# Row normalization on GpSimd with (add, mult), a bias row added by DMA, and the shared expert's first layer issued ahead of its second

## The edit

`end_norm` computes (x + (-mean)) * rstd instead of (x - mean) * rstd; ScalarE writes the negated mean with one more small activation per tile. `out_ln_b` is added to the stream by 16 accumulating DMAs of GpSimd's queue, each a broadcast row onto 128 partitions, and the 16 VectorE adds go. `hsh` gets four chunk buffers; `shared1(2)` stands ahead of the row-map matmuls, `shared1(3)` ahead of the gate transposes, then `shared2` of all chunks, with the transposes of the first expert tile ahead of the last chunk.

```diff
     def end_rstd(a, st, q, lt):
...
+        a.activation(endneg[:, lt:lt + 1], lnmv[:, lt, 0:1], AF.Copy,
+                     scale=-1.0)
...
     def end_norm(v, st, q, lt):
...
-        v.tensor_scalar(xrow(st, lt), stream[:, lt, :], lnmv[:, lt, 0:1],
-                        endrstd[:, lt:lt + 1], op0=Alu.subtract, op1=Alu.mult
+        v.tensor_scalar(xrow(st, lt), stream[:, lt, :], endneg[:, lt:lt + 1],
+                        endrstd[:, lt:lt + 1], op0=Alu.add, op1=Alu.mult
                         ).then_inc(sm["ln_norm"], 1)
...
     def gpsimd_attn_b(e):
...
-        e.dma_start(outb_b, OutLnB.broadcast_to([128, D])
-                    ).then_inc(sm["d_outln"], 16)
+        for lt in range(NLT):
+            e.wait_ge(sm["ln_norm"], 33 + lt)
+            e.dma_start(stream[:, lt, :], OutLnB.broadcast_to([128, D]),
+                        accum_op=Alu.add).then_inc(sm["d_outb"], 16)
...
     def tensor_ffn(e, f):
...
         shared1(1)
+        shared1(2)
...
         mm.then_inc(sm["f_map"], 1)
+        shared1(3)
         e.wait_ge(sm["f_gb"], f + 1)
...
-        shared2(0)
-        shared2(1)
-        for lc in range(2, 4):
-            shared1(lc)
+        for lc in range(3):
             shared2(lc)
         e.wait_ge(sm["f_sgelu"], (f + 1) * 16)
+        rows(0)
+        shared2(3)
         e.wait_ge(sm["f_sres"], (f + 1) * 16)
-        rows(0)
...
     def scalar_ffn(e, f):
...
-                if lc >= 2:
-                    e.wait_ge(sm["f_sw2"], f * 16 + (lc - 2) * 4 + 4)
-                e.activation(hsh[:, lc % 2, m, :], psA[:, ts(m, 512)],
+                if f == 0 and lc == 2:
+                    e.wait_ge(sm["d_xn"], XN_ROWS[0])
+                e.activation(hsh[:, lc, m, :], psA[:, ts(m, 512)],
...
     def vector_ffn(e, f):
...
+        for lt in range(12):
+            shared(lt)
         rows(0)
+        for lt in range(12, NLT):
+            shared(lt)
...
     def vector_attn_b(e):
...
-                if t == 3 and 8 <= g < 8 + NLT:
-
-                    o = stream[:, g - 8, :]
-                    e.wait_ge(sm["d_outln"], 32)
-                    e.tensor_tensor(o, o, outb_b, Alu.add
-                                    ).then_inc(sm["b_rb"], 1)
```

More of the change, by code:

```diff
@@ L109, in build_nc @@
         "b_otr",
-        "b_proj", "b_qev", "b_qk", "b_rb", "b_rec", "b_res",
+        "b_proj", "b_qev", "b_qk", "b_rec", "b_res",
         "b_rstd", "b_sumsq", "b_var", "b_vev", "b_vlog",
@@ L113, in build_nc @@
         "d_cast", "d_const", "d_eb0",
-        "d_ffn_cast", "d_out", "d_outln",
+        "d_ffn_cast", "d_out", "d_outln", "d_outb",
         "d_pbw1", "d_tbl", "d_wkv", "d_wo", "d_wq",
@@ L186, in build_nc @@
     Ra = sbuf("Ra", [128, 2, 64], F32)
-    endlog, endrstd, endshift = (Sa[:, 0, ts(i, 16)] for i in range(3))
+    endlog, endrstd, endneg = (Sa[:, 0, ts(i, 16)] for i in range(3))
     bqk = sbuf("bqk", [128, 9], F32)
@@ L268, in build_nc @@
     xtok = cb(arA, 0, [16, 1024])
-    hsh = cb(arA, 16384, [2, 4, 512])
+    hsh = cb(arA, 16384, [4, 4, 512])
     ws1 = cb(arB, 0, [4, 8, 128])
@@ L330, in build_nc @@
     outg_b = cb(arC, 0, [1024])
-    outb_b = cb(arC, 1024, [1024])
     kT = cb(arC, 2048, [2048])
@@ L1055, in shared2 @@
                     for hc in range(4):
-                        e.matmul(o, hsh[:, lc % 2, hc, ts(lt % 4)],
+                        e.matmul(o, hsh[:, lc, hc, ts(lt % 4)],
                                  ws2[:, hc, ts(dc, 512)],
@@ L1845, in vector_ffn, with shared @@
                       ).then_inc(sm["f_gext"], 1)
-        for lt in range(NLT):
+        def shared(lt):
             e.wait_ge(sm["f_sw2"], f * 16 + lt + 1)
@@ L1990, in vector_attn_b @@
                     output(COPY_AT[r])
-                if t == 3 and 8 <= g < 8 + NLT:
-                    o = stream[:, g - 8, :]
-                    e.wait_ge(sm["d_outln"], 32)
-                    e.tensor_tensor(o, o, outb_b, Alu.add
-                                    ).then_inc(sm["b_rb"], 1)
         normalize(NGEN - 1)
         output(NGEN - 1)
-        e.wait_ge(sm["d_outln"], 32)
+        e.wait_ge(sm["d_outln"], 16)
+        e.wait_ge(sm["d_outb"], NLT * 16)
         def variance(lt):
@@ L2025, in vector_attn_b @@
             e.wait_ge(sm["b_rstd"], lt + 1)
-            e.wait_ge(sm["b_rb"], lt + 1)
             e.scalar_tensor_tensor(stream[:, lt, :], yw, onrm[:, lt, 2:3],
```

## What the kernel has to compute

```python
x = x + attn_a(layernorm(x))      # 16 heads; only the softmax diagonal scales v
x = x + ffn(layernorm(x))
x = x + attn_b(layernorm(x))      # 16 query heads, one k/v head, causal, position table
x = x + ffn(layernorm(x))

def attn_b(x):
    ...
    return layernorm(out @ Wo, out_ln_g, out_ln_b)   # * g + b

def ffn(x):                        # 8 experts, top 2, hidden 512
    scores = sigmoid(x @ gate_W) * route_scale
    w = top-2 scores, normalized to sum 1
    expert_out = sum over the token's two experts e of
                 w_e * (gelu(x @ W1[e] + b1[e]) @ W2[e] + b2[e])
    shared = gelu(x @ Ws1 + bs1) @ Ws2 + bs2
    return expert_out + shared
```

## The kernel as it stood

| what | us |
|---|---|
| median of 3 runs | 2085.84 |
| range | 2080.75 to 2086.53 |
| the profiled execution's own time | 2093.69 |
| its span, slowest core | 2092.1 |
| spans of the other cores | 2034.3 to 2088.1 |
| busy PE / DVE / ACT / POOL | 1574.5 / 1240.6 / 1104.3 / 479.7 |

### Profiler output for the unedited kernel

One profiled execution on the slowest core, in us unless ns is written; L12 is line 12 of the kernel. 1 busy time (PEld: TensorE's weight loads), 2 busy tenths in 40 slices (PEclk: granted clock), 3 DMA queues, 4 the chain that ended last, 5 costly groups with the idle time before them and its releaser, 6 DMA issues.

```text
span 2092.1 us, 35397 instructions; the slowest of 8 cores (2034.3 to 2092.1 us)
## 1 busy us (share of the span) xinstructions
PE 1574.5 (75%) x11659; PEld 744.4 (36%) x11659; DVE 1240.6 (59%) x1797; ACT 1104.3 (53%) x1845; POOL 479.7 (23%) x411
## 2 busy tenths in 40 slices
PE   4775898899888966888882787877777659788820
PEld 1332222222222233255561344444443323555510
DVE  1664688888887665433336847787776653333335
ACT  3664899999999723012121227798995521111200
POOL 1000000000000074146552200000004630445551
PEclk9997888898888976899996999799999869998965
DMA  8012444433446311278976415111210121676779
GB/s 197 20 16 41 75 61 66 61 51 56 56 71 74 36 66 56 67 229 268 296 247 204 147 56 112 52 62 72 82 42 27 71 87 37 223 241 222 242 257 308
DMA packets 83201, 243.32 MB, mean 116 GB/s; under 512 B 25648, under 2 KB 30256, under 8 KB 74834
## 3 DMA queue, kind: packets, MB, share of 16 engines
q0 software_dynamic: 47648, 143.28, 29.4%
q1 hardware_dynamic: 33074, 89.38, 12.4%
q10 hardware_dynamic: 2304, 8.39, 1.0%
HBM read 321.76 MB, written 76.62 MB: 190 GB/s over the span
## 4 chain that ended last, share of the span: by engine, by line
PE 48%; issue 16%; ACT 14%; DVE 8%; DMA 6%; POOL 5%; another core or an unknown queue 1%; ACTq 0%; SPq 0%; DVEq 0%; POOLq 0%
PE psB L934 7%; ACT arC L1471 6%; PE psB L1095 6%; PE psA L1081 5%; ACT arD L1402 4%; PE psA L978 4%; PE psB L1056 3%; PE psA L1159 3%; POOL arA L558 3%; DMA xnT<-w_b,widx 2%; PE psA L1042 2%; PE psA L882 2%; PE psB L949 2%; PE psB L978 2%; DMA xnT<-ys,arC 2%
## 5 line engine op out<-in xcount | busy, mean ns | idle before, releaser
L1471 ACT ACTIVATE arC<-psA 128x1024 bf16<-128x1024 f32 (+1 forms) x320 | 264.8, 906 | 41.3 <-PE psA L1229 23.3
L1435 ACT ACTIVATE arA<-psA,b1all 128x128 bf16<-128x128 f32 x312 | 89.2, 368 | 349.8 <-PE psA L1081 168.2
L1869 DVE COPY arA<-psB 128x1024 f32<-128x1024 f32 x78 | 95.5, 1225 | 245.7 <-PE psB L1095 173.7
L934 PE MATMUL psB<-xnT,arC 128*128 128x512 bf16 x768 | 234.1, 398 | 7.2 <-DVE arA L1664 6.1
L1983 DVE TENSOR_TENSOR arD<-arC,arA 128x1024 bf16<-128x1024 bf16 (+1 forms) x320 | 189.6, 608 | 77.3 <-ACT arC L1471 63.1
L1402 ACT ACTIVATE arD<-psA 128x1024 bf16<-128x1024 f32 x171 | 214.6, 1255 | 31.3 <-PE psA L982 31.2
L558 POOL TENSOR_SCALAR arA<-stream,lnmv,Sa 128x1024 bf16<-128x1024 f32 x24 | 100.3, 4188 | 450.0 <-ACT Sa L552 450.0
L1686 DVE TENSOR_REDUCE Sa<-arC 128x1 f32<-128x1024 f32 x128 | 156.0, 1219 | 67.2 <-ACT arC L1408 65.7
L978 PE MATMUL psA<-arA 64*128 64x512 bf16 x342 | 143.7, 421 | 32.3 <-ACT arD L1402 17.9
L1686 DVE TENSOR_REDUCE Sa<-xn_tok 128x1 f32<-128x1024 f32 x128 | 155.9, 1218 | 15.4 <-ACT xn_tok L1408 10.7
L1229 PE MATMUL psA<-arA,arC 64*128 64x512 bf16 (+3 forms) x640 | 121.8, 372 | 38.8 <-ACT arC L1471 33.6
(11 more groups left out here) (346 smaller groups left out, 3086.4 us busy)
## 6 DMA issues: line engine op xcount, KB each, us to landing
ys<-arA SPq DMA_DIRECT2D x78, 512.0 KB
w_b<-W_t POOLq DMA_DIRECT2D x16, 1024.0 KB, 19.3
stream<-x SPq DMA_DIRECT2D x16, 512.0 KB, 12.8
arA<-tbl SPq DMA_DIRECT2D x8, 1024.0 KB, 5.7
out<-stream ACTq DMA_DIRECT2D x16, 512.0 KB
arC<-w_inT_t POOLq DMA_DIRECT2D x24, 256.0 KB, 3.8
xn<-arA SPq DMA_DIRECT2D x24, 256.0 KB, 2.0
arA<-tbl SPq DMA_DIRECT2D x8, 768.0 KB, 4.1
```

Source lines behind the costliest of these rows:

```text
L934: mm = e.matmul(ps, wring[:, j % 6, kk, :], xnT[:, kk, ts(lsub, 512)], start=(kk == 0), stop=(kk == 7))
L1471: e.activation(ering[:, r % 3, :, a:512], sbank(n)[:, :, a:512], AF.Exp, bias=-CSTAB, scale=0.125).then_inc(sm["b_exp"], 1)
```

## Expected

It took TensorE's waits for GpSimd's normalization, the FFN routing and VectorE's products as the limit. 30 us from the FFNs, 27 from normalization and 5 from attention made 62 us, so 2024 us, between 1990 and 2056.

## On the chip

Run time went down by 3.9%.

| | before | after |
|---|---|---|
| median, us | 2086.19 (2080.75 to 2112.8, 4 runs) | 2001.45 (2001.02 to 2007.34, 4 runs) |
| ratio | | 0.9609, 95% interval 0.958 to 0.9637 |
| span of the slowest core in the profile | 2092.1 (core 1) | 2000.3 (core 3) |
| busy PE / DVE / ACT / POOL in it | 1574.5 / 1240.6 / 1104.3 / 479.7 | 1526.4 / 1233.1 / 1103.9 / 399.8 |

The kernel became 3.9% faster. Executions and dies that ran disturbed, at a lower clock than their neighbours, are left out of the ratios throughout, and stages are read from undisturbed dies.

The account below looks back on a forecast made before the run.

Parts of the forecast that it names:

- the three sources: Both FFNs' routing, counted at 30 us; GpSimd's normalization in the tails, 27 us; VectorE's additions in the second attention, 5 us.
- the new order in the FFNs: Both FFNs: late first-layer chunks moved into the routing; about 18 us per FFN, 36 for both, counted as 30.
- the two late first-layer chunks: FFN routing: these chunks, 14.1 us, move into its gaps and fill about 11.3 us of them.
- the clock would stay up: FFN second layer: work without a gap keeps the clock up, about seven blocks at 0.89 us less each, 6 us.
- the routing would slip by 2 us: FFN routing: its end comes 2 us later, since map and transposes queue behind the inserted chunks.
- the expert tiles might wait for weights: Expert tiles after the FFN reorder: they may then wait for weights, so 30 us are counted instead of 36.
- The wait for the first expert tile: FFN, TensorE's wait for the first expert tile: 1 us, expected to go.
- GpSimd's addition: Normalization in both tails: a 4.19 us row takes about half the time, chance two in three; 27 us at full.
- The second tail's term: Second projection tail: TensorE loses most of its 29.9 us of waits for GpSimd's normalization, say 22 us.
- the first tail's: First projection tail, where normalization rows follow without a pause: 8 us before VectorE sets the pace.
- The score loop: Second attention: TensorE waits 15.9 us for VectorE's products; taking 16 adds off VectorE gives 5 us.
- The way to slower that the forecast named: Accumulating DMAs delay table loads, negation lengthens the tail loop, normalization unchanged, expert stage waits for weights: 2097 us; slower 0.03.

## Looking back

### Why the prediction was right, and where its sizes were off

The forecast was 2024 us, between 1990 and 2056; measured were 2001.45, a gain of 85 us where 62 were forecast. The direction and each of the three sources were right, and each was undersized. How the two smaller ones work was only partly seen: in both, a part of the gain is TensorE's granted clock, which the forecast counted in the FFNs alone.

**The main cause is the new order in the FFNs, 36 to 40 us.** The forecast said that the two late first-layer chunks would fill the routing's gaps, that the clock would stay up, and that the routing would slip by 2 us. The first and the last happened, and the second for the most part: with the old order alone put back, the shared expert takes 62 to 66 us per FFN instead of 44 to 46, and the routing is 1 to 3 us shorter. As a whole that kernel took 0.976 of the time of the kernel before, where the whole change took 0.961. On core 1 of the two compared profiles the two stages together fell by 17.2 and 18.6 us, on core 0 by 19.6 and 20.8. Two steps of the sum were off. It worked out 36 us and then counted 30, since the expert tiles might wait for weights and give some back; they did not, as the first expert stage took 229 to 249 us after and 232 to 257 before. And it sized the clock at 6 us per FFN, from seven blocks of the second layer (four matmuls each) at the lower level; the trace of before has three and most of a fourth. These four took 9.0 us against 5.2 at the full level, bias matmuls included, and two took 4.2 against 2.6 after, so the clock gave 2 us there, and 4 in the second FFN, where all blocks of after ran at the full level. The chunks themselves (14.1 us) and their gelu waits (2.2 us) carry most of the rest. The wait for the first expert tile, counted at 1 us, did not go: it was 1.6 us before and is 1.7 after in the first FFN.

**GpSimd's addition, 29 us, was 27 in the forecast**, under the condition, put at two in three, that a row gets cheaper by half. It got cheaper by more than two thirds, from 3.78 us in the first tail and 4.4 to 4.5 in most of the second to 1.19, and with the subtraction alone put back it took 3.78 and 4.4 again. That it would be cheaper was a bet at these odds, without a row that showed it. With (add, mult) alone in the kernel before, the kernel took 0.985 of its time, 32 us (21 to 42). The tails fell by 11.0 and 17.7 us, and not by more, since GpSimd no longer sets their pace. In the second tail TensorE's waits for GpSimd fell from 29.9 to 4.4 us, but those for ScalarE's copies rose from 6.5 to 20.9, so that only 11.1 us of waits went; the other 6.6 us are TensorE's busy time, 79.9 us before and 73.3 after for the same matmuls, at a granted clock of 0.84 and 0.90. The timeline of VectorE in the second tail of the changed kernel, core 1 (start us, us, instruction):

```profile
1551.75 1.28 DVE L2029 SCALAR_TENSOR_TENSOR stream<-arD,lnb,stream 128x1024 f32<-128x1024 f32 x1
1553.13 0.69 DVE L537 BATCH_NORM_STATS2 bnst<-stream 128x6 f32<-128x512 f32 x1
1553.74 0.68 DVE L538 BATCH_NORM_STATS2 bnst<-stream 128x6 f32<-128x512 f32 x1
1554.53 0.21 DVE L541 BATCH_NORM_AGGREGATE lnmv<-bnst 128x2 f32<-128x12 f32 x1
...
1555.83 0.96 DVE L2007 TENSOR_TENSOR lnb<-lnb 128x1 f32<-128x1 f32 x1
1556.90 0.16 DVE L2010 SCALAR_TENSOR_TENSOR lnb<-lnb 128x1 f32<-128x1 f32 x1
1557.07 1.28 DVE L2029 SCALAR_TENSOR_TENSOR stream<-arD,lnb,stream 128x1024 f32<-128x1024 f32 x1
```

One row takes 5.32 us (1551.75 to 1557.07) and VectorE is at work nearly all of it, 0.8 us because the product of two single columns (L2007) takes 0.96 us beside GpSimd instead of 0.16; with the subtraction two rows took 13.8 us. The second tail's term was 22 us and measured 17.7, the first tail's 8 and measured 11.0.

**The score loop was the worst-sized step: 5 us forecast, 13 to 16 measured on six of eight cores.** The forecast took TensorE's 15.9 us of waits for VectorE's products and counted on 5 of them. This is the step whose mechanism was wrong. Those waits fell by more, from 17.0 us with the additions to 4.5 without, but the waits for ScalarE's exponentials grew by 10.6 us in the same stretch, and all of TensorE's waits in the loop added up to 66.9 us before and 66.5 after on core 1. What went is busy time, 247.5 us before and 234.0 after for the same matmuls, as the mean granted clock of the loop rose from 0.92 to 0.98. That the additions held the clock down is shown by the pair of kernels that differ in them alone: 0.67 in the 10 us after the first of them, 1.00 in the same stretch without. On cores 4 to 7 of both the loop took 312 to 316 us with them and 301 to 302 with neither them nor the DMAs. By what steps an addition on VectorE brings TensorE's clock down, no run shows.

**The way to slower that the forecast named did act, on two cores of eight in the profile of the changed kernel.** It said that the accumulating DMAs would hold up the table loads. The DMA issues of the changed kernel, core 3, 1120 to 1330 us (KB each, median us to landing):

```profile
stream<-out_ln_b POOLq DMA_DIRECT2D x16, 512.0 KB, 58.1
arA<-tbl SPq DMA_DIRECT2D x8, 512.0 KB, 23.1
```

The same of the kernel before, core 3, 1150 to 1360 us:

```profile
arA<-tbl SPq DMA_DIRECT2D x8, 512.0 KB, 4.1
```

A table load that landed in 4.1 us takes 23.1. On core 5 of the changed kernel it took 13.6 us and cost nothing, since loads are issued ahead. VectorE's waits for tables in the loop, core 3 of the changed kernel:

```profile
DVE arD L1991 <- DMA arA<-tbl: 21.1, 5, 9.2
```

against 6.5 to 6.8 us on six of the eight cores, and 6.4 to 6.8 us on all eight of the kernel before. The two cores with more, 2 and 3 (18.7 and 21.1), are those whose loop takes 308.6 and 310.5 us instead of 301 to 303. Core 3 is the slowest in this profile, so there 7 to 9 us of the gain were given back, and the additions' removal gained about 4 us net on it. On another chip, on cores 4 to 7, the loop took 301 to 310 us in two kernels with the DMAs (one with the old order, one with the old subtraction) and 301 to 302 with neither DMAs nor additions, longest where the waits for tables were longest.

**Not explained:** the last stage, expert tiles and combine, shortened by 4.5 to 25 us on cores 0 to 3 of the two compared profiles and changed by -2 to +3 us on the other four. The other chips show no such effect: with the normalization alone, with both other parts of before, the stage took 260.7 to 284.3 us, with the whole change on the same chip 257.1 to 286.4. Whether earlier weight loads help it here or the one profile of before caught these cores at a bad moment, no run tells. What the stages do add up to, 29 us for the tails, 36 to 40 for the order and 4 to 15 for the additions, is 69 to 84 us; the ratio is 82 us of 2086.

### What to carry to other kernels

On GpSimd write a difference as an addition of the negative, where the negation is a small instruction elsewhere: the one changed operation was worth 29 us of 2086. Independent matmuls belong into a phase in which TensorE waits on a chain of small VectorE instructions, if there are buffers for their results; here the stages behind gave nothing of it back. A wait that is taken away can come back as a wait for the next engine in the ring, so add up all of TensorE's waits, its busy time and the granted clock of the stage, before and after: in the score loop the sum of the waits stayed and the busy time fell by 13.5 us. A DMA that replaces an instruction is best placed where no load with a deadline runs beside it: here it gave back up to 9 us.

### What the runs showed of the hardware

- GpSimd's tensor-scalar over 128 x 1024 elements (float32 in, bfloat16 out) took 1.19 us as (add, mult) and 3.78 us as (subtract, mult), from the same operands. The Trainium skill, GPSIMD Engine Reference, section 3.1 "Elementwise — side-by-side cycle accounting", gives about 1.8 cycles per element at 1.2 GHz as the best case of a tight unrolled loop; an estimate from that page is 1.5 us for 1024 elements. The same section gives 1.03 cycles per element for bodies that its read and write ports bound (k ≤ 2), an estimate of 0.9 us. The traces decide: the addition lies between the two, and the subtraction takes 2.5 times the first estimate.
- VectorE's product of two single columns (L2007) has both inputs in SBUF. In the second tail of the changed kernel, core 1, 13 of the 16 started 0.2 us after the start of a GpSimd row (as at 1555.83, the row lasting from 1555.59 to 1556.78) and took 0.96 to 0.99 us; the other three, two with no row running and one 0.04 us after a row's start, took 0.15 to 0.16. In the kernel before, those that started 3.6 us into a longer row took 0.15 us, and one that started 0.2 us after a row's start took 0.99 with the row lasting on, so it is not the whole row that such a product waits for. GpSimd's own row with the subtraction took 3.78 us in the first tail and a median of 4.46 in the second, where VectorE's addition to the stream (L2027) has two inputs in SBUF. The Trainium skill, SBUF — State Buffer, section "Who interferes with whom", says that a VectorE instruction with two SBUF inputs contends with a GpSimd instruction that reads SBUF. The trace agrees that each of the two lengthens the other, with these numbers.
- Between two kernels that differ in sixteen VectorE additions of 1.22 us alone, TensorE's granted clock over 50 us of the score loop was 0.81 to 0.86 with them and 1.00 without, on four cores each.
- Sixteen accumulating DMAs of 512 KB, each a broadcast of one row, came with a DMA share of 0.96 to 1.00 in the first 50 us of the loop and 0.58 to 0.96 in the next 50, over the eight cores, at 135 to 199 GB/s, and landed 44 to 62 us after issue in the median of a core. Table loads of 512 KB beside them landed after 12 to 23 us instead of 4.
